# A decoder kernel: the edge matrices of the attention cells multiplied into their projections, keys and values of a cell made one cell earlier

### What does this kernel compute?

```python
# transformer block: the self attention keeps the diagonal only, so its output is v
sa = v @ sa_out_w.T + sa_out_b            # v = tgt @ qkv_w.T + qkv_b, third part
x = _ln(tgt + sa, ln1_g, ln1_b)
...
# the six cells (8 heads, d = 128)
for c in range(6):
    nsrc = min(c + 1, 5)
    snode = c - nsrc
    eq, ek, ev = (lind + nsrc - 1, lind, lind + nsrc // 2)
    in_q, in_k, in_v = (c - 1, snode, snode + nsrc // 2)
    q = ew[c, 0] * (nodes[in_q] @ We[eq] + be[eq])
    k = ew[c, 1] * (nodes[in_k] @ We[ek] + be[ek])
    v = ew[c, 2] * (nodes[in_v] @ We[ev] + be[ev])
    o = _mha(q, k, v, Wq[c], Wk[c], Wv[c], Wo[c])   # softmax(qWq (kWk)^T / 4) vWv, times Wo
    nodes[c] = act_w[c] * o + q
    lind += nsrc
```

### Which lines change?

The edge matrix of a cell is multiplied into its query, key and value matrices once, at the start, on TensorE; VectorE copies the 18 products out of PSUM and scales them with the edge weight. In the loop, one product per query, key and value then takes the place of two, and the copies between the two are gone. The part of a node that is its own q (the edge of the query) is now a product of its own that accumulates in the PSUM bank of the output projection. Biases of the edges are carried through the matrices at the start: those of the value into the bias of the node. In the transformer block the value and output matrices are multiplied in the same way, and the jobs own_values and own_out become one.

The order changes as well. The keys of cell c + 1, its spread keys, and its values, where the node that they come from is there, are made between the scores and the turn_p of cell c. The buffers for spread keys become four instead of two, and the values of cells have two places. The priorities of the scheduler and its starting offsets have other numbers.

```diff
+SPREADS = 4
...
-        plan.append(dict(eq=lind + n - 1, ek=lind, ev=lind + n // 2, q=c, k=src + 1, v=src + n // 2 + 1))
+        plan.append(dict(edges=(lind + n - 1, lind, lind + n // 2), q=c, k=src + 1, v=src + n // 2 + 1))
...
+def values_with_keys(c):
+
+    return c == 0 or CELL[c]["v"] < c
...
+    def node(c):
+        return ("project", CELLS[c - 1]) if c else ("turn_x", "x5")
+
+    def cell_keys(a):
+        c = CELL[a.cell]
+        sources = {node(c["k"])} | ({node(c["v"])} if values_with_keys(a.cell) else set())
+        yield ("cell_kv", a, tuple(sources))
+        yield ("blocks", a, (("cell_kv", a),))
+
+    def cell(a):
+        yield ("cell_q", a, (node(a.cell),))
+        if a.cell == 0:
+            yield from cell_keys(a)
+        if not values_with_keys(a.cell):
+            yield ("cell_v", a, (node(CELL[a.cell]["v"]),))
+        yield ("scores", a, (("cell_q", a), ("blocks", a)))
+        if a.cell + 1 < NODES:
+            yield from cell_keys(CELLS[a.cell + 1])
+        yield ("turn_p", a, (("scores", a),))
+        yield ("pv", a, (("turn_p", a), ("cell_kv", a) if values_with_keys(a.cell) else ("cell_v", a)))
+        yield ("turn_o", a, None)
+        yield ("project", a, None)
...
-    yield ("own_values", None)
-    yield ("own_out", None)
+    yield ("own", None, None)
...
-        yield from attention(a)
-    yield ("turn_node", None)
-    yield ("norm", "node")
-    yield ("add_x5", None)
-    yield ("norm", "x6")
+        yield from cell(a)
...
-MIXER_FROM = (0.0, 102.7, 80.2, 289.5)
+MIXER_FROM = (0.0, 102.7, 80.2, 282.2)
 DECODER_FROM = (104.9, 30.7, 0.0, 0.0)
-MIXER_AHEAD = (103.2, -48.0, -81.5, -437.7)
-DECODER_AHEAD = (-14.8, -8.4, -43.8, -94.2)
-NEAR = 0.49
-URGENCY = dict(gate=240, experts_up=-795, turn_comb=672, ssd_out=239, lin2=-40, pv=-483, edges=-94, lin1=1612, qkv=129, turn_p=-56, experts_down=120, blocks=-769, gated=-688, scores=151, add_x5=181, turn_node=-471, dt=-303, turn_y=-409, mixer_out=-1092, z=-159, own_values=-185, own_out=-390, ssd=-280, conv_silu=-790, add_x4=257, cum=-530, norm=175, turn_xs=521, turn_o=132, turn_x=495, project=545, conv=-111)
+MIXER_AHEAD = (168.0, 9.5, -172.4, -484.1)
+DECODER_AHEAD = (-56.4, 14.5, -43.8, 35.0)
+NEAR = 0.45
+URGENCY = dict(gate=354, experts_up=-986, turn_comb=672, ssd_out=232, lin2=-40, pv=-483, lin1=1661, qkv=132, turn_p=-56,
+               experts_down=119, blocks=-898, gated=-688, scores=151, add_x5=166, turn_node=-409,
+               dt=-303, turn_y=-426, mixer_out=-986, z=-219, ssd=-288, conv_silu=-669, add_x4=-33,
+               cum=-370, norm=167, turn_xs=521, turn_o=115, turn_x=326, project=546, conv=-88,
+               cell_q=-159, own=-165)
...
-        if kind == "blocks" and len(blocks) > 1 and blocks[-2] not in used:
+        if kind == "blocks" and len(blocks) >= SPREADS and blocks[-SPREADS] not in used:
...
-        edge_w = sb("edge_w", [P, EDGES, DM])
-        cell_qk_w = sb("cell_qk_w", [P, 2, NODES, P])
-        cell_vo_w = sb("cell_vo_w", [P, 2, NODES, DM])
+        cell_w = sb("cell_w", [P, NODES, 4, DM])
+        cell_out_w = sb("cell_out_w", [P, NODES, DM])
...
-        head_values = sb("head_values", [P, SLOTS, 280])
+        head_values = sb("head_values", [P, SLOTS, 416])
...
-        key_blocks = sb("key_blocks", [P, 2, 4, P])
+        key_blocks = sb("key_blocks", [P, SPREADS, 4, P])
...
+        stage = big[:].rearrange("p s t c -> p (s t) c")
+        edge_turned = stage[:, 0:3 * NODES, :]
+        edge_q = stage[:, 3 * NODES:4 * NODES, :]
+        cell_in = stage[:, 4 * NODES:7 * NODES, :]
...
+            for i in range(3 * NODES):
+                mm(bank[i // 4][:, i % 4 * P:i % 4 * P + P], edge_turned[:, i, :], cell_in[:, i, :])
+                ins = mm(bank[5][:, i:i + 1], cell_in[:, i, :], edge_bias[:, i:i + 1])
+            mm(bank[4][:, 2 * P:3 * P], w("sav"), w("sao"))
+            mm(bank[4][:, 3 * P:4 * P], col("sav").to_broadcast([P, P]), w("sao")).then_inc(fold_full, 1)
+            pe.wait_ge(fold_read, 1)
+            for c in range(NODES):
+                ins = mm(bank[5][:, 32 + c:33 + c], cell_out_w[:, c, :], cell_bias[:, 3 * c + 2:3 * c + 3])
+            ins.then_inc(fold_full, 1)
+            pe.wait_ge(fold_read, 2)
...
-                    elif kind == "edges":
+                    elif kind in ("cell_kv", "cell_q", "cell_v"):
                         c = CELL[a.cell]
                         b = claim((kind, n, s))
-                        if a.cell == 0:
-                            wait_read(pe, ("turn_x", "x5", s))
-                        else:
-                            wait_read(pe, ("project", n - 1, s))
-                        for i, (e, src) in enumerate(((c["eq"], c["q"]), (c["ek"], c["k"]), (c["ev"], c["v"]))):
-                            ins = mm(b[:, i * P:(i + 1) * P], edge_w[:, e, :], tile(s, src))
+                        wanted = {"cell_q": "q", "cell_v": "v",
+                                  "cell_kv": "kv" if values_with_keys(a.cell) else "k"}[kind]
+                        for of in wanted:
+                            if c[of] == 0:
+                                wait_read(pe, ("turn_x", "x5", s))
+                            else:
+                                wait_read(pe, ("project", CELLS[c[of] - 1].n, s))
+                        for i, of in enumerate(wanted):
+                            src = tile(s, c[of])
+                            if of == "v":
+                                ins = mm(b[:, i * P:(i + 1) * P], src, cell_w[:, a.cell, 2, :])
+                            else:
+                                ins = mm(b[:, i * P:(i + 1) * P], cell_w[:, a.cell, "qk".index(of), :], src)
                         filled(ins, (kind, n, s))
...
-                            src_q, src_k, src_v = (edge_T(s, i) for i in range(3))
-                            wait_read(pe, ("edges", n, s))
-                            wq, wk, wv = cell_qk_w[:, 0, a.cell, :], cell_qk_w[:, 1, a.cell, :], cell_vo_w[:, 0, a.cell, :]
...
-                            filled(mm(b[:, 0:TOK], cell_vo_w[:, 1, a.cell, :], attn_T(s, a)), (kind, n, s))
+                            mm(b[:, 0:TOK], cell_w[:, a.cell, 3, :], tile(s, a.cell), stop=False)
+                            wait_read(pe, ("turn_o", n, s))
+                            filled(mm(b[:, 0:TOK], cell_out_w[:, a.cell, :], attn_T(s, a), start=False), (kind, n, s))
...
-                    elif kind == "own_values":
+                    elif kind == "own":
 
                         b = claim((kind, s))
                         wait_read(pe, ("turn_x", "x4", s))
-                        filled(mm(b[:, 0:TOK], w("sav"), x_T(s)), (kind, s))
-                    elif kind == "own_out":
-                        b = claim((kind, s))
-                        wait_read(pe, ("own_values", s))
-                        filled(mm(b[:, 0:DM], sa_T[s], w("sao")), (kind, s))
+                        filled(mm(b[:, 0:DM], x_T(s), w("sav")), (kind, s))
...
-                    elif kind == "edges":
-
-                        b = arrived(act, (kind, what.n, s))
-                        for i in range(3):
-                            c = 3 * what.cell + i
-                            o = ROWS["ew"][0] + c
-                            ins = act.activation(edge_T(s, i), b[:, i * P:(i + 1) * P], ACT.Identity,
-                                                 scale=rows[:, o:o + 1], bias=edge_bias[:, c:c + 1])
-                        read_out(ins, (kind, what.n, s))
-                    elif kind == "qkv" and (what is SELF1 or what.cell is not None):
+                    elif kind in ("cell_kv", "cell_q", "cell_v"):
+                        a = what
+                        job = (kind, a.n, s)
+                        b = arrived(act, job)
+                        o = 3 * a.cell
+                        if kind == "cell_q":
+                            ins = act.activation(queries_T(s, a), b[:, 0:TOK], ACT.Identity, bias=cell_bias[:, o:o + 1])
+                        if kind == "cell_kv":
+                            ins = act.activation(keys_T(s, a), b[:, 0:TOK], ACT.Identity, bias=cell_bias[:, o + 1:o + 2])
+                        if kind == "cell_v" or kind == "cell_kv" and values_with_keys(a.cell):
+                            v = b[:, 0:DM] if kind == "cell_v" else b[:, P:P + DM]
+                            ins = act.activation(values(s, a)[:, :, 0:a.dh], v.rearrange("p (h c) -> p h c", h=a.heads),
+                                                 ACT.Copy)
+                        read_out(ins, job)
+                    elif kind == "qkv" and what is SELF1:
                         job = (kind, what.n, s)
                         b = arrived(act, job)
-                        act.activation(tile(s, q_tile(what), 2), b[:, 0:2 * P].rearrange("p (i t) -> p i t", i=2), ACT.Copy)
+                        act.activation(tile(s, 2, 2), b[:, 0:2 * P].rearrange("p (i t) -> p i t", i=2), ACT.Copy)
...
```

(101 more changed lines are left out.)

56 lines of the change are left out of this document (27 added, 29 removed).

### What did one profiled run look like?

The page is one execution under the profiler, slowest core; times in us unless marked ns, Lnnn a source line. Parts: engine busy times, 40 slices in busy tenths (PEclk is TensorE's granted clock), DMA queues, the critical chain, the costliest instruction groups (busy, mean ns, idle before and its releaser), DMA issues. The chain is left out here.

```text
span 9141.1 us, 149001 instructions
## 1 busy us (share of the span) xinstructions
PE 7374.6 (81%) x52185; PEld 6153.9 (67%) x52185; DVE 6304.3 (69%) x17818; ACT 4547.3 (50%) x11137; POOL 3487.9 (38%) x4246
## 2 busy tenths in 40 slices
PE   6788787877878778787887877878788797887877
PEld 5666666766667666676666766667666676666766
DVE  6766767767676675767767677676776767767655
ACT  4455454554545445454454644546445464454525
POOL 4433434334343342434434344343443434334322
PEclk7898898988989888898888988889788898888978
DMA  1000000000000000000000000000000000000000
GB/s 55 2 1 6 1 6 1 1 6 1 6 1 1 6 1 6 1 1 6 1 6 1 3 4 1 6 1 4 4 1 6 1 4 3 1 6 1 4 1 2
DMA packets 20026, 38.85 MB, mean 4 GB/s; under 512 B 3512, under 2 KB 14144, under 8 KB 18496
## 3 DMA queue, kind: packets, MB, share of 16 engines
q1 hardware_dynamic: 19264, 28.84, 0.9%
HBM read 24.64 MB, written 4.19 MB: 3 GB/s over the span
## 5 line engine op out<-in xcount | busy, mean ns | idle before, releaser
L1330 DVE SCALAR_TENSOR_TENSOR bc<-bank,cols,bc 128x127 f32<-128x127 f32 (+2 forms) x6144 | 1610.2, 338 | 206.2 <-ACT bc L1065 205.5
L768 PEld LDWEIGHTS acc<-head_values,big 128*128 128x128 f32 (+1 forms) x11264 | 1468.6, 212 | 97.6 <-issue 85.2
L768 PE MATMUL acc<-head_values,big 128*128 128x64 f32 (+10 forms) x11264 | 1471.9, 290 | 41.8 <-ACT big L1130 31.1
L1228 POOL TENSOR_TENSOR key_blocks<-big,shape_c 128x512 f32<-128x512 f32 (+1 forms) x576 | 593.2, 1031 | 1789.1 <-ACT head_values L1118 1434.0
L1429 DVE TENSOR_REDUCE top_score<-bank 128x4 f32<-128x512 f32 (+1 forms) x1408 | 902.2, 675 | 526.1 <-PE bank L768 517.9
L1125 ACT ACTIVATE big<-big 128x512 f32<-128x512 f32 (+1 forms) x1408 | 831.7, 622 | 565.8 <-DVE big L1421 562.6
L1238 POOL TENSOR_TENSOR tanh_v<-tanh_v,bc 128x512 f32<-128x512 f32 x512 | 650.8, 1271 | 769.4 <-ACT tanh_v L1076 767.4
L1065 ACT ACTIVATE bc<-bank,cols 128x128 f32<-128x128 f32 x2048 | 772.1, 465 | 332.1 <-PE bank L768 326.5
L768 PE MATMUL bank<-key_blocks,big 64*128 64x512 f32 (+3 forms) x2816 | 747.0, 761 | 198.2 <-DVE bc L1330 63.1
L939 PE MATMUL bank<-shape_c,big 128*128 128x128 f32 (+1 forms) x5632 | 793.8, 291 | 134.6 <-ACT big L1125 131.1
L1421 DVE TENSOR_TENSOR big<-bank,top_score 128x512 f32<-128x512 f32 (+1 forms) x1408 | 896.8, 670 | 0.5
(11 more groups left out here) (162 smaller groups left out, 13147.9 us busy)
## 6 DMA issues: line engine op xcount, KB each, us to landing
x_in_T<-in_x_T SPq DMA_DIRECT2D x16, 256.0 KB, 2.6
x_res<-in_x SPq DMA_DIRECT2D x16, 256.0 KB, 3.5
out_x<-y SPq DMA_DIRECT2D x16, 256.0 KB, 2.2
ctx_T<-in_ctx_T SPq DMA_DIRECT2D x16, 240.0 KB, 2.6
in_w<-in_w_in SPq DMA_DIRECT2D x1, 2320.0 KB
up_w<-in_up SPq DMA_DIRECT2D x1, 2048.0 KB
misc_w<-in_misc SPq DMA_DIRECT2D x1, 1476.0 KB
edge_w<-in_edge SPq DMA_DIRECT2D x1, 1280.0 KB
```

The costliest lines, as they stand in the source:

```text
L768: return pe.matmul(o, lhsT, rhs, start=start, stop=stop, skip_group_check=True)
L1228: pool.tensor_tensor(key_blocks[:, o % 2, :, 0:a.keys], keys_T(s, a)[:, 0:a.keys].unsqueeze(1).to_broadcast(shape), const(f"quad{a.heads}" ...
L1330: ins = dve.scalar_tensor_tensor(out=v[:, t, back:], in0=b[:, t * P:(t + 1) * P - back], scalar=col("taps", TAPS * ch + TAPS - 1 - back), ...
```

### How long did it take before?

| | before |
|---|---|
| time, median of 3 runs | 9114.43 us (9113.16 to 9122.64) |
| profiled execution, its own time | 9143.08 us |
| span of the profile | 9141.1 us |
| mean granted clock of TensorE | 0.864 |
| PE (matmuls) busy | 7374.6 us, 81% |
| VectorE busy | 6304.3 us, 69% |
| ScalarE busy | 4547.3 us, 50% |
| GpSimd busy | 3487.9 us, 38% |

### What was predicted before the run?

TensorE was taken to set the pace of the loop, idling in waits in a fixed order. 9114 - 220 (products) - 30 (waits) + 20 (start) = 8884, said as 8885 us; range 8750 to 9000 us.

### Did it help?

New time over old: 0.9975, so close to no change.

| | before | after |
|---|---|---|
| time, median of 20 runs | 9116.17 us | 9097.02 us |
| ratio, 95% interval | | 0.9975 (0.9966 to 0.9985) |
| profiled execution, span | 9141.1 us | 9099.0 us |
| start, to the first round | 246.0 us | 278.4 us |
| one of the 15 rounds, mean | 562.3 us | 558.1 us |

The kernel became faster by 0.25%, 19 us, where about 230 were forecast. The start ends where the load of the first round's residual is issued. The granted clock stands at either 1.2 or 2.4 GHz in every record of the trace; half-speed time is what the records show at 1.2, and is also 2 x (1 - clock) x length of a window.

What follows compares the result with a forecast made beforehand.

Steps and rivals of the forecast that it cites:

- The price of the products: In the loop, 832 products fewer on TensorE, at 0.22 to 0.304 us each, worth 185 to 253 us; 220 taken.
- The way to the other side: In the loop, removed work becomes TensorE idle time and the clock falls: 2.5% is 11 us a round; 9150 us; slower 0.05.
- Waits in the chain: In the loop, waits for edge copies go and early keys take GpSimd's spreading off the way to scores: 30 us gained.
- The start: Once, before the loop: 38 products and 24 thin ones 12 us, 18 scaled copies and two hand-overs near 8; 20 us added.

### Why was the prediction wrong?

**The main cause.** TensorE's granted clock took back what the removed products would have given. Of a round (one pass of the loop, which runs 15 times), 145.6 us ran at 1.2 GHz before (the half-speed time) and 171.9 us after; a round has 52 products fewer, and PE was still busy for 456.6 us (457.2 before). With 384 products issued a second time, where 832 had been removed, the kernel took 8967.7 us against 9083.8 on the same chip, and the half-speed time fell from 172.6 to 145.3 us. PE's idle time stayed (101.3 us a round, and 100.6 with the repeats), so the gain is that the products ran faster. With 832 issued a second time it took 0.987 of before, on another chip, and the half-speed time was 128.9 us. In the order of before the sign is the same: without 768 edge products the clock fell from 0.869 to 0.856, with 832 issued a second time it rose from 0.863 to 0.874. That the number of products moves the clock is thus shown; whether it does so by the work or by shifting the jobs behind is not. A kernel written with empty instructions in place of the repeats was to tell, but its profile holds none of them, and it took 9082.1 us as the kernel after does.

**The price of the products: the step that failed.** The forecast took 832 products at 0.22 to 0.30 us each, 220 us, as a gain in full; 0.22 us is the price in a dense run. In the kernel before, with its order of jobs, leaving 768 edge products and their copies out won 54.8 us, and issuing 832 products a second time cost 56.8 us: 0.07 us each, either way. In the new order 384 more products made the kernel 116 us faster. So the worth of a product was a third of its dense price in one order and below nothing in the other.

**What the rest of the change was worth.** With 832 products issued a second time the kernel has as many in the loop as before, and keeps the new order and the missing copies. It took 8973.5 us against 9104.0 for the kernel before on the same chip, 130.5 us less, though its start is 28.3 us longer. So the copies, the early keys and the new order are worth about 159 us, where the forecast counted 30 for the waits; and the removal of the products, priced at a gain of 220, gave most of that back: the kernel after, timed on other chips, took 9084 to 9097 us, 110 us or more above that one. Only a part of the 159 us is idle time, 5 us a round (105.1 to 100.0); the half-speed time fell too, from 145.6 to 128.9 us.

**The account of a round.** At the dense price 52 products are 11.6 us. If a repeated product costs that too, which no run shows by itself, the two doses of repeats tell what half-speed time is worth: 384 products more won 7.1 us a round although the 24 of them in a round cost 5.3, for 27.3 us less of half-speed time, 0.45 us per us; all 832 won 9.0 us and cost 11.6, for 43.0 us less, 0.48 per us (here the two profiles are of different chips). The 26.3 us that the change added are then 12 to 13 us, and eat the 11.6. The round became shorter by 4.2 us nonetheless: 3.6 us less of idle time of PE (105.1 before, 101.5 after) and 0.6 us less of busy time. The rounds of one kernel, among themselves, give a lower worth, 0.41 us per us before, 0.30 after and 0.22 with 384 products more, so the figure is known to about a factor of two, and the balance of a few us a round is not settled closer.

The Trainium skill, page "TensorE: Matmul & The Clock Gate", section "HAM oscillation — how this bites in real kernels", prices time at the lower clock at one half of itself, and advises for thin products to keep the engine warm by another loop order or by padding the product. The doses here, 0.45 and 0.48, come close to its half, the rounds among themselves lie below it; the repeats, work added for the clock's sake, paid.

**Where the clock fell.** In the first 200 us of a round the half-speed time is much the same, 80 us before and 85 after. Behind that, where the cells run, it went from 66 to 87 us; with 384 products issued again it was 60 us, with all 832 45 us. The products that were removed stood in the stretch that had been densest: in a round of before, PE is busy for 77% of the first 200 us and for 85% of the 340 us behind (window, length, busy us of PE; the clock is the third from the right).

```profile
5303.22:5503.22 200.00, 154.47 (x1082) 130.82 (x1082) 148.49 (x424) 98.16 (x242) 89.27 (x94) 0.83 0.01 3
5503.22:5843.22 340.00, 289.29 (x2105) 238.58 (x2104) 235.29 (x651) 184.09 (x451) 120.40 (x152) 0.91 0.01 3
```

That the fall lies there is read from the traces; which gap starts which fall was not tried.

**The way to the other side.** The forecast named it: TensorE less busy, the clock lower, 11 us a round for a clock lower by 2.5%. The size was right (0.864 to 0.841 is 2.7%), but it was weighed as a rare case next to the main sum, slower with a chance of 0.05, and not as what removing dense products does. It also expected the removed work to show as idle time; idle time fell, and the products that stayed became slower instead, one untouched group of the mixer from 464.8 to 533.4 us.

**Waits in the chain.** 30 us were counted for the edge copies and the early keys. PE's idle time fell by 3.6 us a round, 54 us in 15 rounds: the direction was right, the size too small. (Values are made early from the third cell on; those of the second, c = 1, come from the node just before it, as its query does.)

**The start.** 20 us were counted, 32.4 were measured. Making the products took 25.9 us, as the whole start waits for TensorE, then for 18 scaled copies (4.74 us), then for six thin products behind those (2.72 us). The forecast counted 38 products and 24 thin ones; the trace has 20 and 24 (88 records). They were still dearer than its 12 us: 16.6 us pass from the first to the first scaled copy (36.42 to 53.01 us), and 8.4 us from there to the products that open the mixer, where near 8 were counted. Another 6.5 us came in the first mixer and were not counted at all.

**The sum, from the profiled executions:** +32.4 us at the start, 15 x 4.2 = 63 us less in the rounds, 11.5 us less in the last section, where the decoder of the last trip runs alone, together 42 us less (19 in the medians of 20 runs). That the last section gave just about the dense price of its 52 products, 11.6 us, is no support for that price: with the products issued twice it took 449.6 us, as long as without them (449.2).

**The size depends on the chip or the time.** The ratio was 0.9975 (0.9966 to 0.9985) in the first 20 runs, whose chip is not on record, 0.9913 (0.9887 to 0.9939) on the chip of the last runs, and 0.9910 on a third set, timed as the kernel written with empty instructions; the kernel after hardly moved (9097, 9084 and 9087 us), the kernel before did (9116, 9165 and 9160 us). Even the largest gain, 81 us, is a third of the forecast.

### What carries over to other kernels?

Where TensorE sets the pace and its granted clock moves, a removed product is worth its dense time less what the clock takes back, so put the half-speed time per round beside the busy time before pricing it, and ask whether the stretch that loses the product is the one that was dense. When busy time stays while records fall, look at the means of groups that nobody touched, of several and not of one: the experts' products, 563.5 us before and 628.7 after, stayed at 623.5 with 832 products issued again, at a higher clock than before. To test it, issue some of the products twice: if the kernel gets faster while the engine idles as long as before, the clock is the bound. Moving the rest of the work together would then be the thing to try; it was not tried here. And when a change removes work and alters the order at once, put the work back alone: here that parted a gain of about 159 us from a loss of 110 us or more. A control has to be looked for in its profile, too: the one with empty instructions was the unchanged kernel.

### What did the runs show of the hardware?

More matmul work made a kernel faster: 384 products more took 1.3% off the time (8967.7 us against 9083.8), and 832 more brought PE's busy time from 7378.0 down to 7263.4 us. In the order of before, 832 more made it slower, by 56.8 us.

Rounds of one execution that run the same instructions in the same order took from 552.0 to 566.4 us, at a granted clock of 0.87 and 0.83.

The same kernel before had its runs at a granted clock of 0.864 to 0.871 and a median of 9104.0 us on one chip, and at 0.859 to 0.865 and 9164.8 us on another, while the kernel after ran at 0.838 to 0.847 on all that it was timed on. What makes the chips differ was not tried.
